# Sampled scores: the maximum over 512 keys taken over 256 pairs of keys, with a Relu and a second product in PSUM

**Profiler page.** The page is one execution under the profiler, slowest core; times in us unless marked ns, Lnnn a source line. Parts: engine busy times, 40 slices in busy tenths (PEclk is TensorE's granted clock), DMA queues, the critical chain, the costliest instruction groups (busy, mean ns, idle before and its releaser), DMA issues. The chain is left out here.

```text
span 4246.1 us, 56597 instructions
## 1 busy us (share of the span) xinstructions
PE 3411.3 (80%) x16875; PEld 2038.3 (48%) x16876; DVE 2215.5 (52%) x4674; ACT 1188.1 (28%) x2091; POOL 1208.5 (28%) x1244
## 2 busy tenths in 40 slices
PE   2777777775886776888699968788854999999998
PEld 1111111114665664555466646566643666666565
DVE  2777777784544345577565545555555222222222
ACT  2111111102332223333255533332415221222121
POOL 2111111102333312223245420100100455555554
PEclk7555555557998767989799979999966999999999
DMA  4433232222111642111234311101120555555553
GB/s 92 82 62 83 58 78 55 52 24 62 41 43 60 202 159 81 59 45 60 69 95 113 68 40 47 43 30 40 40 65 20 141 146 130 157 129 145 154 148 92
DMA packets 291828, 351.55 MB, mean 83 GB/s; under 512 B 47434, under 2 KB 226700, under 8 KB 290700
## 3 DMA queue, kind: packets, MB, share of 16 engines
q1 hardware_dynamic: 149900, 191.02, 13.7%
q10 hardware_dynamic: 94208, 99.43, 10.2%
q0 software_dynamic: 47616, 59.84, 8.2%
HBM read 235.72 MB, written 118.59 MB: 83 GB/s over the span
## 5 line engine op out<-in xcount | busy, mean ns | idle before, releaser
L418 DVE TENSOR_REDUCE b_m<-b_sc 128x2 f32<-128x1024 f32 x512 | 612.2, 1219 | 255.3 <-PE b_sc L291 252.4
L291 PE MATMUL b_sc<-b_ks,b_qs 48*128 48x512 f16 x1024 | 495.7, 589 | 240.7 <-DMA b_ks<-k 135.1
L2291 PE MATMUL k_h<-k_w,k_xT 128*128 x1280 | 578.5, 595 | 0.7 <-DVE k_xT L2358 0.7
L2366 DVE TENSOR_TENSOR k_it<-k_h,k_sl 128x512 f32<-128x512 f32 x160 | 110.7, 692 | 628.0 <-ACT k_sl L2338 628.0
L291 PEld LDWEIGHTS b_sc<-b_ks,b_qs 48*128 48x128 f16 x1024 | 68.9, 107 | 617.3 <-DVE b_m L418 425.4
L2378 POOL DMA_INDIRECT out_dram<-k_y,k_di x160 | 256.2, 1601 | 341.4 <-DMA out_dram<-k_y,k_di 166.6
L2291 PEld LDWEIGHTS k_h<-k_w,k_xT 128*128 128x128 f32 x1280 | 231.7, 191 | 232.4 <-issue 232.3
L2276 PE MATMUL k_yp<-k_wo,k_iT 128*128 x1280 | 303.6, 380 | 0.9 <-ACT k_iT L2330 0.9
L2276 PEld LDWEIGHTS k_yp<-k_wo,k_iT 128*128 128x128 f32 x1280 | 230.7, 190 | 26.8 <-issue 1.6
L42 PE MATMUL s_yp<-s_w2s,s_hs 128*128 128x256 f16 x1536 | 202.2, 293 | 40.8 <-ACT s_hs L1125 26.4
L2338 ACT ACTIVATE k_sl<-k_h 128x512 f32<-128x512 f32 x160 | 95.7, 598 | 463.7 <-PE k_h L2291 463.7
(11 more groups left out here) (354 smaller groups left out, 6006.6 us busy)
## 6 DMA issues: line engine op xcount, KB each, us to landing
k_w<-in_L_ffn_w_dram SPq DMA_DIRECT2D x128, 512.0 KB, 4.6
k_wo<-in_L_ffn_wo_dram SPq DMA_DIRECT2D x64, 512.0 KB, 5.9
g_w<-in_L_ffn_W_dram SPq DMA_DIRECT2D x16, 1024.0 KB, 7.2
b_qs<-q ACTq DMA_DIRECT2D x24, 512.0 KB, 13.5
a_xt<-in_L_attn_x_dram SPq DMA_DIRECT2D x8, 1024.0 KB, 6.9
xs<-a_xs ACTq DMA_DIRECT2D x16, 512.0 KB, 4.0
q_rows<-a_qrow ACTq DMA_DIRECT2D x8, 1024.0 KB, 6.7
q<-a_q ACTq DMA_DIRECT2D x16, 512.0 KB, 6.7
```

Source lines behind the costliest of these rows:

```text
L291: last = pe.matmul(sc[t % 2][:, j, :], qs[ub][:, h0 + j, P * c:P * c + P], ks[ub][:, h0 + j, :], start=True, stop=True)
L418: dve.tensor_reduce(m[ub][:, c, h0:h0 + HG], sc[t % 2][:], AX.X, ALU.max).then_inc(m_ok, 1)
L2291: last = pe.matmul(h[u % 2][:, m, :], xT[u % 2][:, k, :], w01[:, place, m, k, :], start=(k == 0), stop=(k == DC - 1))
L2366: dve.tensor_tensor(it[u % 2][:], h[u % 2][:, 1, :], sl[:], ALU.mult).then_inc(it_ok, 1)
```

**Old kernel.**

| | before |
| --- | --- |
| time, median of 3 runs | 4249.6 us |
| span of the profiled execution | 4246.1 us |
| PE busy | 3411.3 us (80%) |
| DVE busy | 2215.5 us (52%) |
| ACT busy | 1188.1 us (28%) |
| POOL busy | 1208.5 us (28%) |
| maxima, line 418, 512 of them | 612.2 us busy, 1219 ns each |
| scores, line 291, 1024 matmuls | 495.7 us busy |

**Computes.**

```python
Q, K, V = proj(Wq, bq), proj(Wk, bk), proj(Wv, bv)     # (batch 8, head 16, 1024, 16)
K_sample = K[:, :, sample_idx, :]                       # 512 drawn keys
scores_sample = jnp.einsum('bhsd,bhud->bhsu', Q, K_sample) / scale
M = scores_sample.max(axis=-1) - scores_sample.mean(axis=-1)
_, top_idx = jax.lax.top_k(M, u)                        # u = 34
```

**Patch.** With 512 keys k in two halves, max over a pair is max(k1, k2) = relu(k2 - k1) + k1. GpSimd makes the differences of the keys (they stand in the second half of `kc`). A unit now has four heads, half as many units as before (32 per batch): four matmuls of 256 columns with the differences, a Relu on ScalarE in place in PSUM, four matmuls of 256 columns with the first keys added on top, and one maximum of 1024 columns, 256 for each head. Even heads lie on array rows 0 to 47, odd ones on rows 64 to 111. All of PSUM is one ring of four such buffers; the projections' pieces (three turns of x, two projections of Q, one of K, two turns of Q back), now 1024 columns each, take slots of it in a fixed order between the units, two batches ahead. TensorE issues the differences of a unit before the first keys of the unit before it; next to a piece it doesn't. SyncE issues the stores and the loads by head, in 12 transfers instead of 6. M stays in SBUF and is turned at the end. Loops are written out.

The core of the diff:

```diff
-    PARTS = ((0, 0), (0, 1), (1, 0))
-    HG = 2
-    NG = ST * H // HG
...
+    UH = U // 2
+    UNITS = ST * H // 4
+    RING = 4
+    PIECES = {2: ("x", 0), 5: ("x", 1), 8: ("x", 2), 14: ("q", 0), 17: ("q", 1), 21: ("k", 0), 26: ("r", 0), 30: ("r", 1)}
...
+    def plan():
+
+
+        slots = []
+        for a in range(2):
+            slots += [(kind, a, n) for kind, n in PIECES.values()]
+        for b in range(B):
+            t = 0
+            for i in range(UNITS + len(PIECES)):
+                if i in PIECES:
+                    if b + 2 < B:
+                        slots.append((PIECES[i][0], b + 2, PIECES[i][1]))
+                else:
+                    slots.append(("s", b, t))
+                    t += 1
+        return slots
+
+    SLOTS = plan()
...
-        qs = [sb(f"b_qs{u}", [K3, H, S], F16) for u in range(2)]
-        ks = [sb(f"b_ks{u}", [K3, H, U], F16) for u in range(2)]
...
-        w_in, idx_in, idx_next = g.sem("a_w_in"), g.sem("a_idx_in"), g.sem("a_idx_next")
+        qs = [sb(f"b_qs{u}", [P, HP, S], F16) for u in range(2)]
+        ks = [sb(f"b_ks{u}", [P, HP, U], F16) for u in range(2)]
...
+                def by_head(a):
+                    u = a % 2
+                    if a >= 2:
+                        sp.wait_ge(sc_ok, UNITS * (a - 1))
+                    sp.wait_ge(qk_out, 64 * a + 64)
+                    for r, (iq, ik) in enumerate(PARTS):
+                        for par in range(2):
+                            at = 64 * par + HD * r
+                            sp.dma_start(qs[u][at:at + HD, :, :], qv[a, iq, par]).then_inc(s_in[u], 16)
+                            sp.dma_start(ks[u][at:at + HD, :, :], kv[a, ik, par]).then_inc(s_in[u], 16)
...
+                def k_parts(a):
+                    pool.wait_ge(k_ok, 5 * a + 2)
+                    pool.tensor_tensor(kc[:, :, UH:U], k32[:, :, UH:U], k32[:, :, 0:UH], ALU.subtract).then_inc(kd_ok, 1)
+                    pool.wait_ge(kd_ok, a + 1)
+                    pool.wait_ge(k_ok, 5 * a + 5)
+                    pool.tensor_copy(k16[0][:], kc[:]).then_inc(k_lo, 1)
+                    pool.wait_ge(k_lo, 2 * a + 1)
+                    pool.tensor_tensor(k16[1][:], kc[:], k16[0][:], ALU.subtract).then_inc(k_lo, 1)
+
...
+                def half(out, b, t, first):
+
+
+                    c, l0 = t // 4, 2 * (t % 4)
+                    u, k0 = b % 2, UH if first else 0
+                    for pair in range(2):
+                        for par in range(2):
+                            rows = slice(64 * par, 64 * par + K3)
+                            last = pe.matmul(out[:, par, UH * pair:UH * pair + UH], qs[u][rows, l0 + pair, P * c:P * c + P],
+                                             ks[u][rows, l0 + pair, k0:k0 + UH], start=first and pair == 0, stop=True,
+                                             skip_group_check=True)
+                    return last
+
+                def differences(out, b, t):
+                    if t == 0:
+                        pe.wait_ge(s_in[b % 2], 192 * (b // 2 + 1))
+                    half(out, b, t, True).then_inc(dif_ok, 1)
+
+                def firsts(out, b, t):
+                    pe.wait_ge(relu_ok, UNITS * b + t + 1)
+                    half(out, b, t, False).then_inc(sc_ok, 1)
+
+                pe.wait_ge(w_lo, 2)
+                before = None
+                for i, (kind, a, n) in enumerate(SLOTS):
+                    out = ring[i % RING]
+                    if kind == "s":
+                        wait_free(pe, i)
+                        differences(out, a, n)
+                    if before is not None:
+                        firsts(*before)
+                        before = None
...
+                root(0)
+                for i, (kind, a, n) in enumerate(SLOTS):
+                    src = ring[i % RING]
+                    if kind == "s":
+                        act.wait_ge(dif_ok, UNITS * a + n + 1)
+                        act.activation(flat(src), flat(src), ACT.Relu).then_inc(relu_ok, 1)
+                        if n == 16 and a + 3 < B:
+                            root(a + 3)
...
+                def scored(i, b, t):
+                    c, h0 = t // 4, H * b + 4 * (t % 4)
+                    dve.wait_ge(sc_ok, UNITS * b + t + 1)
+                    dve.tensor_reduce(g.m_all[:, c, h0:h0 + 4].rearrange("p (i a) -> p a i", a=2),
+                                      ring[i % RING][:].rearrange("p a (i t) -> p a i t", i=2), AX.X, ALU.max).then_inc(m_ok, 1)
...
+            @block.tensor
+            def _(pe):
+                for c in range(ST):
+                    last = pe.transpose(mt[:, c, :], g.m_all[:, c, :], g.ident[:])
+                last.then_inc(turned, 1)
+
+            @block.scalar
+            def _(act):
+                act.wait_ge(turned, 1)
+                act.copy(m[0][:], mt[:].rearrange("p c t -> p (c t)")).then_inc(m_in, 1)
+
```

More of the change, by code:

```diff
@@ L148, in project_and_score @@
         tmp = sb("a_tmp", [P, NX])
-        x32 = [sb(f"a_x32_{i}", [P, 512]) for i in range(2)]
-        xs = [sb(f"a_xs{i}", [P, DC, NX * P], F16) for i in range(2)]
+        x32 = [sb(f"a_x32_{i}", [P, 1024]) for i in range(2)]
+        xs = [sb(f"a_xs{i}", [P, DC, ROWS], F16) for i in range(2)]
         q32 = sb("a_q32", [P, DC, S])
@@ L166, in project_and_score @@
-        w_in, idx_in, idx_next = g.sem("a_w_in"), g.sem("a_idx_in"), g.sem("a_idx_next")
+        qs = [sb(f"b_qs{u}", [P, HP, S], F16) for u in range(2)]
+        ks = [sb(f"b_ks{u}", [P, HP, U], F16) for u in range(2)]
+        ring = [ctx.enter_context(nc.psum_tensor(f"b_ring{i}", [P, 2, 512], F32)) for i in range(RING)]
+        xs_all = [x[:].rearrange("p k t -> p (k t)") for x in xs]
+        w_in, idx_in, idx_ok = g.sem("a_w_in"), g.sem("a_idx_in"), g.sem("a_idx_ok")
         x_in = [g.sem(f"a_x_in{u}") for u in range(2)]
-        rows_in = g.sem("a_rows_in")
@@ L169, in project_and_score @@
-        bias_ok = g.sem("a_bias_ok")
+        rows_in = [g.sem(f"a_rows_in{u}") for u in range(2)]
+        bias_ok, w_hi, w_lo = g.sem("a_bias_ok"), g.sem("a_w_hi"), g.sem("a_w_lo")
         stats, var_ok, std_ok, rstd_ok, xn_ok = (g.sem("a_" + n) for n in ("stats", "var", "std", "rstd", "xn"))
-        tp_ok, T_ok, pj_ok, q_ok, k_ok = (g.sem("a_" + n) for n in ("tp", "T", "pj", "q", "k"))
-        lo_ok, stored = g.sem("a_lo"), g.sem("a_stored")
-        w_hi, w_lo, x_lo = g.sem("a_w_hi"), g.sem("a_w_lo"), g.sem("a_x_lo")
+        x_tp, x_hi, x_lo = g.sem("a_x_tp"), g.sem("a_x_hi"), g.sem("a_x_lo")
@@ L174, in project_and_score @@
+        q_pj, q_ok, q_lo = g.sem("a_q_pj"), g.sem("a_q"), g.sem("a_q_lo")
+        k_pj, k_ok, kd_ok, k_lo = g.sem("a_k_pj"), g.sem("a_k"), g.sem("a_kd"), g.sem("a_k_lo")
+        r_tp, r_ok = g.sem("a_r_tp"), g.sem("a_r")
+        xs_out, row_out, qk_out = g.sem("a_xs_out"), g.sem("a_row_out"), g.sem("a_qk_out")
         s_in = [g.sem(f"b_in{u}") for u in range(2)]
-        sc_ok, m_ok, mtp_ok, mT_ok, mT_out = (g.sem("b_" + n) for n in ("sc", "m", "mtp", "mT", "mT_out"))
-        NS = 7
-        NTC = 16
@@ L178, in project_and_score @@
-        x_b = g.x.rearrange("(v u) (c p) d -> v u p c d", u=2, p=P)
+        dif_ok, relu_ok, sc_ok, m_ok = (g.sem("b_" + n) for n in ("dif", "relu", "sc", "m"))
+        x_b = g.x.rearrange("b (c p) d -> b p c d", p=P)
         x_rows = g.x.rearrange("b s d -> (b s) d")
         q_rows_b = g.q_rows.rearrange("(b c p h) e -> b p c (h e)", b=B, p=P, h=H)
-        qv = g.q16.rearrange("b i (h e) t -> b i e h t", e=HD)
-        kv = g.k16.rearrange("b i (h e) t -> b i e h t", e=HD)
-        PE_AT = [22 + i for i in range(6)] + [30 + 2 * i // 3 for i in range(12)] + [40 + i for i in range(4)]
@@ L185, in project_and_score, with wait_free @@
[L185 to L192, removed]
+        qv = g.q16.rearrange("b i (l a e) t -> b i a e l t", a=2, e=HD)
+        kv = g.k16.rearrange("b i (l a e) t -> b i a e l t", a=2, e=HD)
+        def wait_free(pe, i):
+            if i < RING:
+                return
+            kind, b, n = SLOTS[i - RING]
+            count = b * COUNTS[kind] + n + 1
+            if kind == "s":
+                pe.wait_ge(m_ok, count)
+            elif kind == "x":
+                pe.wait_ge(x_hi, 2 * count)
+            elif kind == "q":
+                pe.wait_ge(q_ok, 2 * count)
+            elif kind == "k":
+                pe.wait_ge(k_ok, 5 * b + 2)
+            else:
+                pe.wait_ge(r_ok, count)
@@ L199, in _ @@
                 sp.dma_start(bqk[:, 1, :], g.bk.rearrange("(c p) -> p c", p=P)).then_inc(w_in, 16)
[L200 to L205, removed]
+                sp.dma_start(xt[1][:, 0:ST, :], x_b[1]).then_inc(x_in[1], 16)
@@ new lines, in keep @@
+                def keep(a):
+                    sp.wait_ge(x_hi, 6 * a + 6)
+                    sp.wait_ge(x_lo, 3 * a + 3)
+                    for i in range(2):
+                        sp.dma_start(g.xs[a, i], xs[i][:, :, 0:S]).then_inc(xs_out, 16)
```

(261 more changed lines are left out.)

95 lines of the change are left out of this document (17 added, 78 removed).

**Outcome.** The kernel now needs 7.6% less time.

The changed kernel takes 3931.97 us, the median of four runs (3916.26 to 3946.04), against 4253.48 us for the kernel before in its four runs: a ratio of 0.9241, 95% interval 0.9212 to 0.9269, 321 us less. The profiled execution spans 3914.2 us and is the fastest of the four.

The account below looks back on a forecast made before the run. ScalarE and TensorE were to bound the scoring stage together: a 95 us start, six batches of 80 us and two of 42 end it near 660 us instead of 949; with 5 us for M, 3960 us, range 3880 to 4070.

Parts of the forecast that it names:

- 312 us of maxima off VectorE: Scoring stage: halving the maxima to 256 reduces of the same width takes 312 us of work off VectorE.
- TensorE's wait for its keys at a batch's start: Scoring stage before the change: TensorE gets its keys by DMA at a batch's start, 13.45 us in the case shown.
- less than 1.7 us if the row halves overlap: Scores on TensorE: 2048 columns take 1.7 us at the lower clock, less if row halves overlap or the clock rises.
- ScalarE and TensorE bound the stage together: Scoring stage after the change: ScalarE, with 270 us of added Relus, and TensorE become the joint limit.
- The mis-sized term: One unit of scoring: about 1.25 us if Relu and matmuls interlock well, 1.75 us if TensorE stays slow and serial.
- forecast 1.05: Each added Relu of 1024 columns on ScalarE: 1.05 us, estimated from 592 ns for a 512-column copy.
- the unit of 3.2 us that the forecast set against itself: Scoring units whose product, Relu, product and release don't overlap: stage about 1140 us, kernel 4440 us; slower given 0.03.
- 75 us instead of 80: Each of the six batches with projection pieces: 80 us, range 70 to 95, some 40 us of it for pieces.
- the last two 36.5 instead of 42: The last two batches of the scoring stage: 42 us.
- a start of 84 instead of 95 us: Start of the scoring stage: 95 us, near the 91.6 us of the kernel before.
- 605 instead of 660: End of the scoring stage: near 660 us instead of 949.
- Not turning M through DRAM: After scoring: the removed round of M through DRAM gives 5 us more.

**Why the prediction held in its time, and which terms were off.**

The forecast was 3960 us (3880 to 4070) and the kernel takes 3932, against 4253 before. The main cause of the gain is the new order of the work (four PSUM buffers in a ring, the pieces two batches ahead, the loads a batch ahead), more than the halved maxima. With this order but the maxima over all 512 keys kept, the kernel took 4035 us: 224 of the 321 us. In that run VectorE was idle for 14.5 us of the scoring stage, where it had been idle for 191. About half of those gaps, 96 us, were waits at seven batch boundaries for the loads of Q and K by head; issuing these loads late at five boundaries of the changed kernel gave five waits of 16 us and cost 76 us. The other half were short gaps, 0.8 us on average. They went with the ring of four PSUM buffers and the larger pieces two batches ahead; which of these did how much is not shown. Laying all heads on the same array rows in that run, with the maxima over 512 keys, cost only 16 us, so the row halves are not the cause there.

Point by point:

- That the change takes 312 us of maxima off VectorE was right: 612.2 us became 299.6. The forecast named it first and gave it no worth of its own. In the old order, half of each maximum alone gave 117 us, since TensorE's work and longer waits for the loads (146 us) filled 723 of the 749.5 us of that stage. In the new order it gave about 100 us (4035 to 3932): from 729 us the stage's end would fall to 437 without the Relu, and the Relu gives 168 of these 292 us back.
- The forecast named TensorE's wait for its keys at a batch's start, with 13.45 us, but not that seven of them sum to 97.6 us. Its sum was built from the new kernel's parts and held no such wait, without saying why; the new kernel has none between its batches. So the forecast reached the time without pricing the main cause of the gain.
- That the units might cost less than 1.7 us if the row halves overlap was right, and it is needed. With the odd heads on the rows of the even ones a unit cost 1.71 us and the kernel 4040 us, so all that the halved maxima bring was gone. Two matmuls of 512 columns and 48 rows on the two halves span 0.61 us, where two on the same rows spanned 1.03 us before. The Trainium skill, "TensorEngine Tiling (Array Packing)", section "Theoretical Speedup", gives up to 2x where the small dimension is at most 64. The runs agree, with 1.03 to 0.61 us, 1.7 times.
- That ScalarE and TensorE bound the stage together held for the six batches with pieces, where they take turns: ScalarE stands still 2.60 us while x is turned, then TensorE 1.97 us. In the last two batches it failed: VectorE was busy 55.40 of the last 55.40 us. The same page of the Trainium skill, section "PSUM Bottleneck", warns that tiling speeds up TensorE but not the emptying of PSUM, which after a fourfold speedup may become the limit. In these 55 us VectorE, which empties PSUM, was the limit at 1.7 times.
- The mis-sized term is the unit: 1.25 us in the forecast, 1.14 us measured. Relu (1.008 us, forecast 1.05) and matmuls interlock in the batches without pieces, so the unit of 3.2 us that the forecast set against itself didn't come, and maxima follow each other every 1.14 us, less than their own 1.21 us. So six batches took 75 us instead of 80, the last two 36.5 instead of 42. With a start of 84 instead of 95 us the stage ended at 605 instead of 660. Of these 55 us 11 are the start, 32 the six batches and 11 the last two.
- Not turning M through DRAM saved 5.7 us (forecast 5): from the last maximum to the first pick 9.0 us passed before and 3.3 us after.
- The stage ended 344 us earlier and the profile is 332 us shorter. These 12 us, and more, were lost in the last mixture of experts, whose code didn't change: from its first to its last matmul of the first product 946.2 us passed before and 961.6 us after. In the six experiments it took 952 to 967 us, in the old order too; the cause stays open.
- That the time came within 28 us of the forecast, when the stage's end was 55 us off, is in part luck: the 12 us lost behind the stage and 11 us by which the medians differ less than the profiled executions (321 against 332 us) made up for part of the miss.

**What to carry to other kernels.**

When a profile names a busiest engine, take its idle time in the same stretch as seriously as its work: here a new order, which took 176 us of gaps from VectorE, brought twice what halving its maxima then did (224 against about 100 us). Work moved to another engine in the middle of a chain (product, Relu, product) can hold a stage whose engines all look free: ScalarE was busy for 333 of 521 us, and without the Relu the stage was 168 us shorter. Price such work by leaving it out. And before an engine's work is cut, ask who is next: with all heads on the same array rows, halving VectorE's maxima was worth almost nothing (4040 against 4051 us).

**What the runs showed of the hardware.**

- Two matmuls of 48 rows and 512 columns on array rows 0 to 47 and 64 to 111, issued one after the other into the two halves of a PSUM buffer, span 0.61 us, against 1.03 us on the same rows. A unit of the changed kernel cost 1.14 us with the row halves, where VectorE was the limit, and 1.71 us with all heads on rows 0 to 47, where TensorE was; the granted clock was 0.50 in both.
- In the latter, TensorE was busy for 122.95 of 124.40 us and its clock stayed at that lower level.
- Maxima of 128 x 1024 from PSUM last 1.21 to 1.22 us in their rows but start 1.14 us apart when none waits. By these two figures, a sum by durations overstates 512 of them by some 40 us (an estimate).
- With the Relu left out, TensorE no longer waited for ScalarE between two products, and the granted clock of the stage rose from 0.60 to 0.75.
